# Another order for the opening of a two-layer transformer kernel, and mixed attention matrices split into halves later

## The diff under test

- Before anything else TensorE multiplies a tile of zeros by itself nine times, into a PSUM bank that is overwritten later.
- The first two attention matrices come in eight parts and are split part by part, right behind the first slice of W2. The first mixed matrix is made after slice 0, the second after slice 1 and around the first four transposes; slice 2, the last four transposes and slice 3 follow. Slices 0 to 2 go to banks BX and up, the mixed matrices to BV and up.
- ScalarE only copies the mixed matrices out of PSUM, and they are stored whole (1 MB each where it was 2 MB). In slots 2, 4, 10 and 12 of the first pass half of a matrix is loaded, ScalarE copies it to make its high half, VectorE subtracts for the low half, and both halves are stored where the attention looks for them.
- A Silu on one column, which stood near the end of ScalarE's opening, stands at its start. The splitting of weight block 1 stands in another place, and so do some loads, stores and conversions.

The diff, cut to its core (left out are the semaphores' declarations and waits that keep new users of a bank or a buffer behind old ones):

```diff
...
+WARMING = 9
...
+MIX_IN = (2, 4, 10, 12)
...
-    mix_kept = nc.dram_tensor("mix_kept", [2, P, 2 * KD * D], F32).ap()
+    mix_raw = nc.dram_tensor("mix_raw", [2, P, KD * D], F32).ap()
+    mix_kept = nc.dram_tensor("mix_kept", [2, P, 2, KD * D], F32).ap()
...
-        mix_out = [at(f"mix_out{m}", [P, 2, KD, D], F32R, ("xc", "hid")[m]) for m in range(2)]
+        mix_out = [at(f"mix_out{m}", [P, KD, D], F32, ("xc", "hid")[m]) for m in range(2)]
+        warm = at("warm", [P, D], F32R, "w13")
...
+        mix_prep = at("mix_prep", [P, 2, 2, D], F32R, "xn")
+        mix_in_raw = at("mix_in_raw", [P, 2, D], F32, "xn", 4 * KIB)
...
+        mix_raw_in, mix_split_kept = sem("mix_raw_in"), sem("mix_split_kept")
...
-        mix_full, mix_hi_ready, mix_ready = sem("mix_full"), sem("mix_hi_ready"), sem("mix_ready")
+        warm_ready = sem("warm_ready")
+        mix_full, mix_copied = sem("mix_full"), sem("mix_copied")
+        mix_hi_ready, mix_ready = sem("mix_hi_ready"), sem("mix_ready")
...
+            def att_part_raw(j):
...
+                for i in range(2):
+                    sp.dma_start(att_raw[i][:, j, :], t["att_w"][i][:, j, :]).then_inc(att_part_in[j], 16)
...
             def att_in_raw(i):
-                sp.dma_start(att_raw[i % 2][:, :, :], t["att_w"][i]).then_inc(att_in[i], 16)
+                sp.dma_start(att_raw[i % 2][:, :, :], t["att_w"][i]).then_inc(att_in[i - 2], 16)
...
             def mix_store(m):
-                sp.wait_ge(mix_ready, KD * (m + 1))
-                sp.dma_start(mix_kept[m], mix_out[m][:, :, :, :].rearrange("p a k d -> p (a k d)").bitcast(F32)
-                             ).then_inc(mix_stored[m], 16)
+                sp.wait_ge(mix_copied, KD * (m + 1))
+                sp.dma_start(mix_raw[m], mix_out[m][:, :, :].rearrange("p k d -> p (k d)")).then_inc(mix_stored[m], 16)
...
+            def mix_half(r):
...
+                return slice(r % 2 * 2 * D, (r % 2 + 1) * 2 * D)
...
+            def mix_raw_load(r):
+                sp.wait_ge(mix_stored[r // 2], 16)
+                sp.wait_ge(turn_ready, PT if r < 2 else 2 * PT)
+                if r:
+                    sp.wait_ge(mix_split_kept, 16 * r)
+                sp.dma_start(mix_in_raw[:, :, :].rearrange("p k d -> p (k d)"),
+                             mix_raw[r // 2][:, mix_half(r)]).then_inc(mix_raw_in, 16)
...
+            def mix_split_out(r):
+                sp.wait_ge(mix_ready, r + 1)
+                sp.dma_start(mix_kept[r // 2][:, :, mix_half(r)],
+                             mix_prep[:, :, :, :].rearrange("p a k d -> p a (k d)").bitcast(F32)
+                             ).then_inc(mix_split_kept, 16)
...
                 rows_in(n)
+            for j in range(KD):
+                att_part_raw(j)
             rows_in(4)
-            att_in_raw(0)
             rows_in(5)
-            att_in_raw(1)
             x_load(0)
+            for i in range(2):
+                sp.wait_ge(att_lo_done, 2 * KD - 1 + i)
+                att_in_raw(2 + i)
+            sp.wait_ge(fw_ready, 4)
+            rows_in(6)
             x_load(1)
...
             flat_load(0)
-            sp.wait_ge(fw_ready, 4)
-            rows_in(6)
+            scratch_out(0)
             sp.wait_ge(fw_ready, 6)
             rows_in(7)
-            scratch_out(0)
-            for i in range(2):
-                sp.wait_ge(att_lo_done, i + 1)
-                att_in_raw(2 + i)
+            mix_store(0)
             scratch_out(1)
...
             x_load(2)
-            mix_store(0)
-            scratch_out(2)
             sp.wait_ge(fly_ready, len(FW_PARTS))
...
             w13_out(0)
+            scratch_out(2)
             for j in range(4):
...
                 w2_out(s)
+                if s in MIX_IN:
+                    mix_split_out(MIX_IN.index(s))
+                if s + 1 in MIX_IN:
+                    mix_raw_load(MIX_IN.index(s + 1))
...
                 if ps.no == BEFORE_T:
+                    sp.wait_ge(mix_split_kept, 16 * len(MIX_IN))
                     sp.wait_ge(p4_done, T_UNITS)
                     for m in range(2):
-                        sp.wait_ge(mix_stored[m], 16)
                         sp.dma_start(mix_hi[m][:, :, :].rearrange("p k d -> p (k d)").bitcast(F32),
-                                     mix_kept[m][:, 0:KD * D]).then_inc(mix_in[m], 16)
+                                     mix_kept[m][:, 0, :]).then_inc(mix_in[m], 16)
                         sp.dma_start(mix_lo[m][:, :, :].rearrange("p k d -> p (k d)").bitcast(F32),
-                                     mix_kept[m][:, KD * D:]).then_inc(mix_in[m], 16)
+                                     mix_kept[m][:, 1, :]).then_inc(mix_in[m], 16)
                 for s in range(ps.n):
...
-                base = BX if s == 0 else BV
+                base = BX if s < 3 else BV
                 pe.wait_ge(fw_ready if low else fw_hi_ready, n + 1)
...
                     for j in range(4):
-                        if s >= 2 and i == 0 and not low:
-                            pe.wait_ge(turned, TT * (s - 2) + j + 1)
+                        if s and i == 0 and not low:
+                            if s == 1:
+                                pe.wait_ge(fw_out, j + 1)
+                            else:
+                                pe.wait_ge(turned, TT * (s - 2) + j + 1)
                         sign = neg_had if bin(i & j).count("1") % 2 else had
...
-            def mix(m, ks):
-                pe.wait_ge(att_lo_done, 2 * (m + 1))
+            def mix(m, js):
...
                 a, b = 2 * m, 2 * m + 1
-                for k in ks:
-                    if m:
-                        pe.wait_ge(mix_ready, k + 1)
-                    else:
-                        pe.wait_ge(fw_out, k + 1)
-                    for j in range(KD):
-                        last = three(pe, bank(k), att_hi[a][:, j, k * P:(k + 1) * P],
+                for j in js:
+                    pe.wait_ge(att_lo_done, 2 * KD + 2 if m else 2 * j + 2)
+                    for k in range(KD):
+                        if m and j == 0:
+                            pe.wait_ge(mix_copied, k + 1)
+                        last = three(pe, bank(BV + k), att_hi[a][:, j, k * P:(k + 1) * P],
                                      att_lo[a][:, j, k * P:(k + 1) * P], att_hi[b][:, j, :], att_lo[b][:, j, :],
                                      j == 0, j == KD - 1)
-                    last.then_inc(mix_full, 1)
+                        if j == KD - 1:
+                            last.then_inc(mix_full, 1)
...
                     pe.wait_ge(xn_ready, n + 1)
-                    pe.wait_ge(fw_out, TT * (c + 1) + i + 1)
-                    turn(xn[:, i, :], BV + i).then_inc(turn_ready, 1)
+                    if c:
+                        pe.wait_ge(mix_copied, KD + i + 1)
+                    else:
+                        pe.wait_ge(fw_out, TT + i + 1)
+                    turn(xn[:, i, :], (BV if c else BX) + i).then_inc(turn_ready, 1)
...
+            pe.wait_ge(warm_ready, 1)
+            for _ in range(WARMING):
+                pe.matmul(bank(RING + 2), warm[:, 0:P], warm[:, :], start=True, stop=True)
             pe.wait_ge(had_ready, 2)
             fw_slice(0)
+            mix(0, range(KD))
             fw_slice(1)
-            mix(0, (0, 1, 2))
+            mix(1, (0, 1, 2))
             pe.wait_ge(consts_in, 48)
             start_turns(0)
-            mix(0, (3,))
+            mix(1, (3,))
             fw_slice(2)
-            mix(1, (0, 1))
             start_turns(1)
-            mix(1, (2, 3))
             fw_slice(3)
...
                     act.wait_ge(scratch_done[j], 32)
-                copy(stage_of(s, j), bank((BV if s else BX) + j), AF.Copy, scale=0.5 * HA ** -0.5).then_inc(fw_out, 1)
+                copy(stage_of(s, j), bank((BX if s < 3 else BV) + j), AF.Copy, scale=0.5 * HA ** -0.5).then_inc(fw_out, 1)
...
+            def att_part_split(j):
+                act.wait_ge(att_part_in[j], 32)
+                for i in range(2):
+                    copy(att_hi[i][:, j, :], att_raw[i][:, j, :], AF.Copy).then_inc(att_hi_done, 1)
             def att_split(i):
-                act.wait_ge(att_in[i], 16)
+                act.wait_ge(att_in[i - 2], 16)
                 copy(att_hi[i][:, :, :], att_raw[i % 2][:, :, :], AF.Copy).then_inc(att_hi_done, 1)
-            def mix_split(m):
+            def mix_copy(m):
                 act.wait_ge(mix_full, KD * (m + 1))
                 for k in range(KD):
-                    copy(mix_out[m][:, 0, k, :], bank(k), AF.Copy).then_inc(mix_hi_ready, 1)
+                    copy(mix_out[m][:, k, :], bank(BV + k), AF.Copy).then_inc(mix_copied, 1)
...
+            def mix_high(r):
+                act.wait_ge(mix_raw_in, 16 * (r + 1))
+                copy(mix_prep[:, 0, :, :], mix_in_raw[:, :, :], AF.Copy).then_inc(mix_hi_ready, 1)
...
                 elif s in ps.norms:
+                    if ps.no == 0 and s == ps.norms[0]:
```

(110 more changed lines are left out.)

## What the kernel has to compute

```python
# x: 4 x 512 x 512 float32; D = 512, hidden sizes 2048, 1408 and 256
x = x + 0.5 * ffn0(layernorm(x), W1, W2, W3)     # fwht(silu(x W1^T) * (x W3^T)) W2^T, fwht over 2048
x = x + attn0(layernorm(x), qkv, o_proj, gamma, beta)   # causal softmax attention
x = x + 0.5 * ffn0(layernorm(x), W1, W2, W3)
x = x + 0.5 * ffn1(layernorm(x), gate_w, up_w, down_w, gate_s, up_s, down_s)  # ternary weights
x = x + attn1(layernorm(x), B, C, D)              # tanh(x B^T) C^T + D * x
x = x + 0.5 * ffn1(layernorm(x), gate_w, up_w, down_w, gate_s, up_s, down_s)
```

## The kernel as it stood

| | |
|---|---|
| median of 3 runs | 1720.47 us (1720.34 to 1723.22) |
| profiled execution: time, span | 1721.68 us, 1719.9 us |
| TensorE busy | 1702.7 us, 99% of the span |
| VectorE busy | 1154.5 us, 67% |
| ScalarE busy | 824.3 us, 48% |
| TensorE's granted clock | 1.00 |

### One profiled run, no edit

How to read it: one execution, slowest core, us unless ns; L and a number is a source line. 1 busy time by engine, 2 the same in 40 slices (tenths; PEclk the granted TensorE clock), 3 DMA queues, 4 the chain that set the end, 5 groups by cost and what they waited for, 6 DMA issues and landing times.

```text
span 1719.9 us, 21451 instructions
## 1 busy us (share of the span) xinstructions
PE 1702.7 (99%) x7696; PEld 1391.1 (81%) x7696; DVE 1154.5 (67%) x1806; ACT 824.3 (48%) x1350; POOL 124.9 (7%) x184
## 2 busy tenths in 40 slices
PE   7999999999999999999999999999999999999998
PEld 5788888888888888888888888888787778787786
DVE  8977678677775555754446554457668769867866
ACT  5745544455675543434223343223556456655534
POOL 1000000000012220000000000000000144100001
PEclk9999999999999999999999999999999999999999
DMA  9775555699985000244345343344656653466666
GB/s 331 266 287 216 220 198 194 237 364 367 371 337 206 1 1 1 106 170 151 137 154 193 137 165 137 148 156 165 220 220 223 237 211 118 146 221 227 233 220 221
DMA packets 89627, 340.34 MB, mean 198 GB/s; under 512 B 9392, under 2 KB 20016, under 8 KB 83888
## 3 DMA queue, kind: packets, MB, share of 16 engines
q1 hardware_dynamic: 89520, 338.94, 53.1%
HBM read 259.73 MB, written 79.17 MB: 197 GB/s over the span
## 4 chain that ended last, share of the span: by engine, by line
PE 93%; DVE 4%; issue 1%; ACT 1%; DMA 1%; POOL 0%; SPq 0%; ACTq 0%; DVEq 0%
PE psum L521 34%; PE psum L523 29%; PE psum L525 26%; PE psum L763 2%; DVE xc_lo L1889 1%; DVE x L1922 1%; PE psum L732 0%; DMA w<-w_kept 0%; DVE att_lo L1863 0%; PE psum L1000 0%; DVE hid L1946 0%; DMA x<-in_w2a 0%; DVE w L1909 0%; ACT fw_hi L1128 0%; DVE psum L1956 0%
## 5 line engine op out<-in xcount | busy, mean ns | idle before, releaser
L521 PE MATMUL psum<-xc_hi,w 128*128 128x512 f32 x1544 | 609.9, 395 | 2.1 <-DVE xc_lo L1889 1.0
L523 PE MATMUL psum<-xc_lo,w 128*128 128x512 f32 x1544 | 602.3, 390 | 0.0
L525 PE MATMUL psum<-xc_hi,w 128*128 128x512 f32 x928 | 361.3, 389 | 0.0
L521 PEld LDWEIGHTS psum<-xc_hi,w 128*128 128x128 f32 x1544 | 289.8, 188 | 84.0 <-ACT psum L1270 8.1
L521 PE MATMUL psum<-w,hid 128*128 128x512 f32 x864 | 338.0, 391 | 0.6 <-DVE y L1929 0.2
L525 PE MATMUL psum<-w,hid 128*128 128x512 f32 x864 | 336.5, 390 | 0.0
L523 PEld LDWEIGHTS psum<-xc_lo,w 128*128 128x128 f32 x1544 | 290.1, 188 | 56.7
L1922 DVE TENSOR_TENSOR x<-psum,x 128x512 f32<-128x512 f32 x256 | 173.2, 688 | 149.1 <-PE psum L525 148.8
L523 PE MATMUL psum<-w,hid 128*128 128x512 f32 x544 | 211.8, 389 | 0.0
L1946 DVE TENSOR_TENSOR hid<-sg,hid 128x512 fp32r<-128x512 f32 x216 | 148.9, 699 | 93.4 <-ACT hid L1291 91.4
L525 PEld LDWEIGHTS psum<-xc_hi,w 128*128 128x128 f32 x928 | 174.2, 188 | 36.4
(11 more groups left out here) (164 smaller groups left out, 2010.0 us busy)
## 6 DMA issues: line engine op xcount, KB each, us to landing
w<-w_kept SPq DMA_DIRECT2D x186, 448.0 KB, 4.3
w<-w_kept SPq DMA_DIRECT2D x93, 896.0 KB, 6.4
w<-w_kept SPq DMA_DIRECT2D x94, 512.0 KB, 7.2
w_kept<-w SPq DMA_DIRECT2D x16, 1792.0 KB, 7.4
w_kept<-prep SPq DMA_DIRECT2D x12, 1792.0 KB, 7.6
w_kept<-w SPq DMA_DIRECT2D x16, 512.0 KB, 6.3
w_kept<-prep SPq DMA_DIRECT2D x12, 512.0 KB, 8.9
att_raw<-in_att_w SPq DMA_DIRECT2D x4, 1024.0 KB, 9.0
```

The costliest lines, as they stand in the source:

```text
L521: pe.matmul(out, a_hi, b_hi, start=start, stop=False, skip_group_check=onto)
L523: last = pe.matmul(out, a_hi, b_lo, start=False, stop=stop and zero == "a", skip_group_check=onto)
L525: last = pe.matmul(out, a_lo, b_hi, start=False, stop=stop, skip_group_check=onto)
```

## Timing with the edit

About level: a run takes 0.17% less time than it did.

| | before | after |
|---|---|---|
| median of 20 runs each | 1720.59 us (1719.70 to 1723.22) | 1718.02 us (1715.02 to 1719.66) |
| ratio, 95% interval | | 0.9983 (0.9976 to 0.9989) |
| profiled execution: time, span | 1721.68 us, 1719.9 us | 1718.44 us, 1716.6 us |
| TensorE busy | 1702.7 us | 1705.0 us, of it 4.1 us for the zeros |

The kernel became faster by 0.17%, some 2.6 to 2.9 us. That is inside the range of the prediction, but short of its 4.5 us, and the median is short of 0.2% too; the interval reaches from 0.11% to 0.24%.

What follows compares the result with a forecast made beforehand. TensorE was taken to bound the kernel, losing time only in the opening. An earlier pass start, 3.8 us, plus 0.7 us of slot 0's gap gave 4.5 us, so 1716.0 us, range 1713.0 to 1719.5.

Steps and rivals of the forecast that it cites:

- VectorE's relief: In the opening, VectorE, nearly full there, sheds eight subtractions, 5.0 us, which brings the first conversions forward.
- TensorE loses about 7 us in the opening, and the waits around slices 1 and 2 go: From 5.98 to 67.30 us about 7 us are lost; the 1.30 us wait and smaller ones around it go, 2 us.
- The zeros save 1.2 us: Before 5.98 us zeros take over the slow pace of the first eight matmuls; 1.2 us counted, as rows come singly.
- a wait came back: In the opening, some waits come back around slice 2, the second transposes and the first conversion; no separate size given.
- The pass begins at 63.5 us: The first product of the pass comes at about 63.5 us where it was at 67.30, a gain of 3.8 us.
- The gap in slot 0 closes by 0.7 us: Slot 0 of the pass loses 1.04 us at 73.96 us; 0.7 us of that gap closes.
- The deferred splitting costs nothing, since a slot has slack: In each of four slots it costs VectorE and ScalarE about 1.2 us; slack elsewhere in a slot, so nothing counted.
- The forecast's way to a slower kernel: In four slots ScalarE or VectorE waits for a late load or store, 1.5 to 2 us each; 1724.5 us; slower 0.07.
- VectorE's fullest stretch: Among the slots taking the deferred splitting, VectorE was put at 9.20 us of 10 in the fullest stretch.

## Review

### Why the forecast had the right mechanism and too large a gain

The change gained 2.6 us in the medians (1720.59 to 1718.02 us, ratio 0.9983); 4.5 us had been forecast. The main cause of the gain is that TensorE, which bounds the kernel, hardly waits any more between slice 0 of W2 and the first pass. In the kernel before it spent 67.30 − 15.19 = 52.1 us there, in the changed kernel 64.22 − 16.45 = 47.8 us, 4.3 us less. The same stretch took 47.8 us in the profiles of the changed kernel without the zeros and with more of them, so it doesn't hang on how slice 0 went; with the first half split in slot 3 it was 49.8 us, and 48.2 with the zeros in the gaps as well, since VectorE's conversion came late. About two thirds of the 4.3 us is the new order, the rest VectorE's relief: with the mixed matrices split in the opening as before, and the new order kept, that stretch took 65.51 − 16.10 = 49.4 us, 2.7 us less than before. The time of that kernel was 1720.13 us beside 1721.58 for the kernel before, ratio 0.9991, where the whole change has 0.9983. The two intervals, 0.9982 to 1.0000 and 0.9976 to 0.9989, overlap; the shares come from one profile of each kernel. What the new order holds besides TensorE's own was not taken apart: ScalarE's Silu, before which it loaded a table for 1.28 us at 55.73 us in the kernel before, stands at the start now, and weight splits and conversions have moved. How much of the gain is theirs stays open.

The steps of the forecast in turn:

- **TensorE loses about 7 us in the opening, and the waits around slices 1 and 2 go.** Right as to the waits, too small as to their worth. With the zeros' 1.2 us left out, 2.6 us were forecast up to the pass, and 4.3 us were gained. In the kernel before slices 1 and 2 waited 1.30 us (at 16.48 us), 0.43 and 0.77 us:

```profile
19.02 2.11 PE L732 MATMUL psum<-fw_hi,had 128*128 128x512 f32 x8 [0.43 <-ACT fw_hi L1128]
39.31 4.60 PE L732 MATMUL psum<-fw_hi,had 128*128 128x512 f32 x16 [0.77 <-ACT xs L1155]
```

All three are gone. The first mixed matrix, fed in parts, covers the butterflies and splits of slice 1. As forecast, a wait came back, of 0.8 us, ahead of slice 3.
- **The zeros save 1.2 us.** This step failed. Added alone to the kernel before they changed nothing (1721.95 beside 1721.58 us, ratio 0.9999), and taken out of the changed kernel they were not missed (1717.57 us, ratio 0.9977). Slice 0 ended at 16.45 us with them and at 16.34 without them. The profiles show two things that took the gain away. The rows of slice 0 come from VectorE one by one, so that a TensorE at its full pace waits: it was idle for 0.62 and 0.99 us behind the zeros. And in this profile the granted clock was 0.50, that is 1.2 GHz, from 8.6 to 12.0 us, right behind that idle time, so the pace that the zeros had bought was taken away again. With zeros put into most of the gaps as well, the clock stayed at 1.00 and slice 0 ended at 15.81 us. With the zeros as they are and the first half matrix split one slot later, which changes nothing in the opening, it ended at 14.99 us: the end of slice 0 differs as much between executions as between kernels.
- **How the clock behaves is not a constant of the kernel.** Of the four profiles with nine zeros and two gaps behind them two show the fall and two do not, so a gap is not enough for it. The two with the fall are those with the longer idle time behind the zeros (1.61 and 1.53 us in sum, where the others have 1.29 and 1.00); four profiles don't show that this decides it. Neither of the two with fifteen zeros, one with 0.48 us of idle time left and one with none, shows the fall. Without zeros, eight products ran at the slow pace in the kernel before and twelve in the changed one, after a start at 5.98 and 6.08 us. The Trainium skill, "TensorE: Matmul & The Clock Gate", section "What's actually happening", says that the gate's rhythm is free-running and not tied to the kernel's start, so that the number of cold (slow) matmuls differs from run to run. These counts agree with that, though one profile of each kernel doesn't prove it.
- **The pass begins at 63.5 us.** It began at 64.22. That this is near is in part luck, since two misses cancel: the stretch behind slice 0 gave 4.3 us where 2.6 were forecast, which alone would have brought 63.0 us, and slice 0 ended 1.26 us later than in the kernel before where it was to end 1.2 us earlier.
- **The gap in slot 0 closes by 0.7 us.** Here more was gained than forecast: the gaps of 1.04 and 0.28 us at 74 and 84 us in the kernel before became 0.13 us from 70 to 80 us and none from 80 to 90. The second of them is this one:

```profile
84.10 0.50 PE L521 MATMUL psum<-xc_hi,w 128*128 128x512 f32 x1 [0.28 <-DVE psum L1956]
```

- **The deferred splitting costs nothing, since a slot has slack.** Wrong in slot 2. The splitting took what was forecast, 1.05 us of ScalarE and 1.22 us of VectorE, and both have the time, but the data weren't there: the DMA engines were busy for the whole of 85 to 100 us (share 1.02, and 1.01 in the kernel before), the load of the half matrix took 10.8 us, ScalarE waited 1.95 us for it in order, and the bank that it seeds for the next slot was late, by 0.62 us for TensorE at 102.19 us. TensorE was busy for 19.25 of the 20 us from 100 to 120 us where it had been busy for all of them. The forecast's way to a slower kernel was this wait, four times; it came once. With the first half split in slot 3 the gap was gone. The forecast also took 9.20 us of 10 for VectorE's fullest stretch, from 140 to 150 us; in the kernel before it was busy for 9.82 us from 70 to 80 us, where none of the splitting was put.

The fall of 3.31 us at the third normalisation is the same account: 3.08 us at the pass's start, 1.2 us of gaps closed in slots 0 and 1, 0.75 us lost in slot 2. That makes 3.5 us, 0.2 us more than was measured there; the lines don't tell where these went. In these two profiles little is lost or gained behind it: 3.49 us stand at the last normalisation. The profiled executions are 3.2 us apart, the medians 2.6 us.

Three variants of the changed kernel were to bring more; their ratios (0.9976, 0.9979 and 0.9976) can't be told from 0.9983, and the profiles show what each met next. With zeros in the gaps, the pass began 0.62 us earlier, but it gave 1.0 us back before the third normalisation. With the first half split in slot 3, TensorE left the opening at 62.9 us and stood for 1.82 us, for a conversion of VectorE that a load had held up by 3.06 us. With both edits the third normalisation began at 126.06 us, 2.4 us earlier than in the changed kernel, at a median of 1716.50 us beside 1721.28 for the kernel before; the interval (0.9964 to 0.9987) is too wide to call that a further gain. Most of what this profile has over the one with slot 3 alone is that the same load came sooner (VectorE waited 1.44 us for it, and TensorE 0.20 us for VectorE), which neither edit is shown to have caused.

What stays open is what makes the clock fall in some executions and not in others, and where the spread of the changed kernel's times (1715.0 to 1719.7 us) comes from. The clock alone doesn't explain it: the mean granted clock of the fastest execution was 0.999 and that of the slowest 1.000. And the stretch from the third normalisation to the last took from 1384.2 to 1387.4 us in the eight profiles, so that part of the spread arises far behind the opening. Of no kernel is there more than one profile.

### What to carry to other kernels

Zeros ahead of the first product brought nothing here, where the products behind them still waited for their data: measure when the operands arrive before counting the slow matmuls as a gain, and look whether the clock holds through the gaps behind. Work that moves from a busy opening into later slots brings its loads with it; ask for each slot not only whether the engines have time, but whether the DMA engines are full when its data is issued, and who stands behind it in the same engine's order. And when a stage gets faster by a microsecond or two, look for the wait that is next in line, since here a late load stood at the start of two such waits (a bank seeded late in slot 2, and a conversion late at the pass's start), and each took back what another edit had gained. Before an edit is credited with a gain between two profiles, look whether a load that it doesn't touch came sooner.

### What was not expected of the hardware

A kernel's slow first matmuls are not a fixed toll. TensorE began within 0.1 us of the same time in two kernels with the same first products, and the slow pace lasted to 9.5 us in one and 11.6 us in the other; in two profiles the clock fell back to 0.50 in the first 10 us, behind idle times of less than 1 us each. The profile's column of the granted clock reads 1.00 for the slow products at the very start as well (0.40 to 0.49 us from one to the next, where later ones take 0.227), so that there the pace, and not the column, shows the slow clock.
